# A chunk's row of maxima by eight transfers instead of TensorE products and ScalarE copies

## Chip, cores and metric

The kernel runs on the eight NeuronCores of one Trainium2 chip, each core working on its own share of the output with no exchange between cores. The metric is the device time in microseconds (us) of the slowest core.

## What is computed

Four layers in sequence on an input of 2 x 64 channels x 96 x 96 pixels. Cut to what matters:

```python
# layer 0: attention over all N = 9216 pixels, C = 64
f = einsum('bnc,bcm->bnm', theta(x), phi(x));  attn = softmax(f, axis=-1)
x = batch_norm(conv1x1(einsum('bnm,bmc->bnc', attn, g(x)))) + x
# layer 1: per-pixel 3x3 filters, leaky relu, a 1-D convolution of 9 taps, + x
# layer 2: attention again, with queries and keys of 8 channels, values of 32
s = einsum('bki,bkj->bij', f, g);  A = softmax(s, axis=-1)
x = gamma * conv1x1(einsum('bcj,bij->bci', h, A)) + x
# layer 3: group norm, gates, two gated scans (along the width, along the height), + x
```

A softmax needs the maximum over the 9216 keys of each query. How it reaches the scores is what this change is about.

## The kernel before

**Chunks and tiles.** Each attention is split into 18 chunks (LCH) of 512 queries (QC). Chunks are numbered cg = 0 to 17 for the first attention and 18 to 35 for the second. A chunk runs over 72 tiles of 128 keys (TILES), two tiles to a pair, so 36 pairs p (PAIRS) to a chunk. For each tile TensorE makes the scores of two tiles ahead (SAHEAD) into one of three PSUM banks (L1199 in the first attention, three fp16 products per half there and four in the first three tiles of a chunk; L1268 in the second, one product per half), ScalarE takes the exponential (L794), and TensorE multiplies it with the values (L1158). In the first attention VectorE and GpSimd also add up the exponentials for the denominators (L1569, L628).

**Maxima ahead of time.** While chunk cg runs, TensorE also makes the products for the maxima of the next chunks (maxima_of, L1139), one unit per tile: units e = 1 and e = 0 of pair p belong to step v = p + 8 (AHEAD) of chunk cg + 1, from p = 28 on to the first steps of cg + 2. VectorE reduces them to one number per query (L1593). For three in four units of the first attention ScalarE first takes the positive part (L847) and VectorE reduces both in one instruction (L1584). The last unit of a chunk is made in pair 27, and in pair 28 VectorE reduces a chunk's partial maxima to four columns mx (L1605 in the first attention, L1607 and L1608 in the second). In the first attention ScalarE scales them to fp16 in mx16 at pair 30 (L836, MAXIMA_AT). The four columns hold one query per partition: column qt, partition k is query 128 qt + k.

**From columns to a row.** The scores are a product of keys and queries, so the maximum is subtracted by one more row of the contraction: the keys' side holds the constant 128 in partitions 0 and 64, the queries' side the maximum of each query, negative and divided by 128. In the first attention that row lies in QS (two buffers, chosen by cg % 2), multiplied with KS, as the last product of each of a chunk's first three tiles. In the second it is row 0 and row 64 of the query tile QA itself. To turn four columns into a row, max_row issues eight TensorE products (L1110) of a broadcast column with an fp16 identity, at pair 31 or 30 (ROW_AT), which puts the row on all partitions of a PSUM bank. ScalarE then copies it, negated, in pair 32 or 31 (SHIFT_AT): all 128 partitions into QS (L831) in the first attention, partitions 0 and 64 into QA in two instructions (L895) in the second. The first score of a new chunk waits for this (scores_begin), two tiles before the old chunk ends.

**The first chunk** of each attention has no chunk before it. Its maxima come from first_pass, in which TensorE, ScalarE and VectorE go over all keys (L1122, L785, L1523 to L1539). In the first attention the row, then the queries of the second chunk (L1100) and a small bias product (L1253) follow on TensorE before the scores. In the second, the scores follow the row at once.

**Banks.** Everything TensorE makes beside scores and values shares three PSUM banks (RING). ring_order() writes down the order of all claims ("max" units, "queries", "row", "den", "spread", "bias"). ring_places() gives each claim, in that order, the bank whose "until" is smallest, and raises that "until" to the current turn plus the claim's HOLDS value (3 for most, 5 for queries, 4 for row; doubled for the queries of each attention's third chunk). A claim waits until the previous owner of its bank is done: for a "max" unit its reduction, for "queries" the semaphore q_ready, which VectorE raises after the remainder of the rounded queries (L1489). "queries" for chunk cg + 2 is claimed after tile 0 of chunk cg, and VectorE makes the remainder in pair 1, after that pair's maxima.

**Queues.** TensorE, VectorE, ScalarE and GpSimd each work through a fixed order of instructions. SyncE issues the image loads, six key transfers (L558), two halo transfers for layer 1 (L562, L563) and the four output transfers (L567).

Of the kernel before, what the change touches and what calls it, by code (L numbers as in the profile page):

```python
# [15 lines left out]
P = 128  # L16
# [44 lines left out]
ROUND_AT, ROW_AT, SHIFT_AT, JOIN_AT = 1, (31, 30), (32, 31), 2  # L61
# [7 lines left out]
HOLDS = {"max": 3, "queries": 5, "row": 4, "den": 3, "spread": 4, "bias": 3}  # L69
# [13 lines left out]
VT = 64  # L83

# [60 lines left out]
def ring_order():  # L145


    for att in range(2):
        base, end = att * LCH, (att + 1) * LCH
        yield "queries", base  # L150
        yield "row", base
# [3 lines left out]
        for cg in range(base, end):  # L155
            for p in range(PAIRS):
                for e in (1, 0):
                    for to, v in steps_at(cg, p):
                        yield "max", to, v, e
                    if p == 0 and e == 1 and cg + 2 < end:  # L160
                        yield "queries", cg + 2
                if cg > base:
                    if p == DENOMINATOR_AT[att]:
                        yield "den", cg - 1
                    if p == SPREAD_AT[att]:
                        yield "spread", cg - 1
                if p == ROW_AT[att] and cg + 1 < end:
                    yield "row", cg + 1
# [177 lines left out]
def conv_seq(nc, image, params, out):  # L346
    ctx = ExitStack()
    with ctx:
# [51 lines left out]
        ident16 = sb("ident16", [P, P], F16)  # L400
# [92 lines left out]
        ident_ready = sem("ident_ready")  # L493
        mrow_ready = sem("mrow_ready")
# [50 lines left out]

        @block.sync
        def _(sp):
# [22 lines left out]
        def side(i):  # L570
            return slice(C * i, C * i + C)

        def wait(eng, semaphore, value):


            if not isinstance(value, int) or value > 0:
                eng.wait_ge(semaphore, value)


        @block.gpsimd  # L580
        def _(pool):
            pool.memset(KS[:, :], 0.0).then_inc(zeroed, 1)
# [156 lines left out]
        def _(act):  # L739
# [24 lines left out]
            def take_ident():  # L764


                act.wait_ge(rest_loaded, 16)
                act.activation(ident16[:, :], ident, ACT.Copy).then_inc(ident_ready, 1)

# [51 lines left out]
            def attend0():  # L821
# [27 lines left out]
                take_ident()  # L849
                round_queries(0)  # L850
                first_pass(0)
                shift(0)
                round_queries(1)
                for cg in range(LCH):
                    for i in range(TILES):
# [18 lines left out]
                        if p == SHIFT_AT[0] and cg < LCH - 1:  # L874
                            shift(cg + 1)
# [6 lines left out]
            def attend1():  # L882
# [17 lines left out]
                shift(LCH)  # L900
                round_queries(LCH + 1)
                for cg in range(LCH, 2 * LCH):
                    for i in range(TILES):
# [9 lines left out]
                        if i == 2 * SHIFT_AT[1] + 1 and cg < 2 * LCH - 1:  # L913
                            shift(cg + 1)
# [133 lines left out]
        def _(pe):  # L1048
# [27 lines left out]
            def freed(key):  # L1076
# [7 lines left out]
                return {"queries": (q_ready, cg + 1), "den": (rcol_ready, cg + 1), "row": (shift_ready, cg + 1),  # L1084
# [94 lines left out]
            def attend0():  # L1179
# [35 lines left out]
                def chunk(cg, first, last):  # L1215
                    for i in range(TILES):
# [24 lines left out]
                        if p == ROW_AT[0] and not last:  # L1241
                            max_row(cg + 1)
# [6 lines left out]
                pe.wait_ge(ident_ready, 1)  # L1249
                pe.wait_ge(zeroed, 3)  # L1250
                max_row(0)
# [10 lines left out]
            def attend1():  # L1262
# [19 lines left out]
                def chunk(cg, first, last):  # L1282
                    begin = cg * TILES
                    for i in range(TILES):
# [13 lines left out]
                        if t == 1 and p == ROW_AT[1] and not last:  # L1298
                            max_row(cg + 1)
# [5 lines left out]
                max_row(LCH)  # L1305
# [141 lines left out]
        def _(dve):  # L1447
# [68 lines left out]
            def first_pass(att):  # L1516


                for kk in range(KCH // 2):
                    for s in range(2):  # L1520
# [10 lines left out]
                        if kk == KCH // 2 - 1:  # L1531
                            if s == 0:
                                wait(dve, mrow_ready, att * LCH)
# [3 lines left out]
                dve.tensor_scalar(mx16[:, 0:QT:2], mx[:, 0:QT:2], 1.0 / SHIFT_SCALE, None, ALU.mult)  # L1537
                dve.wait_ge(rm_step, 2 * (att + 1))
                dve.tensor_copy(mx16[:, 1:QT:2], rmx[:, :]).then_inc(max_final, 1)  # L1539
# [56 lines left out]
            def final_max(cg):  # L1596
# [6 lines left out]
                dve.wait_ge(mrow_ready, cg)  # L1603
# [4 lines left out]
                dve.tensor_scalar(mx16[:, :], mx[:, :], 1.0 / SHIFT_SCALE, None, ALU.mult).then_inc(max_final, 1)  # L1608
# [292 lines left out]
```

## Time and profile before

| | |
|---|---|
| median of 3 runs | 2498.67 us (2498.2 to 2499.79) |
| profiled execution | 2500.65 us, span of its slowest core (core 5) 2498.8 us |
| spans of the eight cores | 2492.9 to 2498.8 us, granted TensorE clock 0.964 to 0.966 |
| first attention, running chunks | about 144 to 1276 us |
| layer 1 | about 1276 to 1460 us |
| second attention, running chunks | about 1580 to 2402 us |
| busy over the span | TensorE 94%, VectorE 87%, ScalarE 76%, GpSimd 52% |

The span is the time from the first to the last instruction of a core; the profiled execution's own time lies 1.85 us above it. PE is TensorE, PEld its weight loads, DVE VectorE, ACT ScalarE, POOL GpSimd, SPq the queue of SyncE. L with a number is a line of the kernel. A matmul's record is longer than the distance between the starts of two of them, since they are pipelined: read the starts.

### The profile page before, as it was taken

What the parts mean: (1) busy time and instruction counts of PE and PEld (TensorE: products, weight loads), DVE (VectorE), ACT (ScalarE), POOL (GpSimd) and SP (SyncE); (2) the same over time, 40 slices, a digit from 0 to 9 for tenths busy, and PEclk for the clock granted to TensorE, in tenths of its full rate; (3) what the DMA queues carried; (4) which work ended last, traced back from release to release, by engine and by line L of the source; (5) the groups of instructions that cost most, each with busy time, mean ns of one, the idle gap of its engine ahead of it and who ended that gap; (6) DMA issues with size and microseconds to landing.
All of it is one profiled execution on the core that took longest, in us unless ns stands there. A gap on an engine that the chain in (4) does not pass through costs nothing. (4 is left out here: it accounts for less than half of the span.)

```text
span 2498.8 us, 89332 instructions; the slowest of 8 cores (2492.9 to 2498.8 us)
## 1 busy us (share of the span) xinstructions
PE 2336.4 (94%) x38823; PEld 1495.4 (60%) x38823; DVE 2185.9 (87%) x3633; ACT 1909.9 (76%) x3461; POOL 1289.2 (52%) x866
## 2 busy tenths in 40 slices
PE   5899999999999999999995877999999999999997
PEld 2456666666666666666763543666666666666666
DVE  6899999999999999999996968999999999999952
ACT  4677888888888878887772335888888888888894
POOL 5479999999999999999993730000000000000000
PEclk7899999999999999999996996999999999999997
DMA  3000000000000000000000000000000000000000
GB/s 98 2 3 2 3 3 3 3 3 3 3 2 3 2 3 3 2 3 3 2 3 1 1 1 1 2 2 2 3 3 2 3 3 2 3 2 3 2 2 11
DMA packets 2201, 12.45 MB, mean 5 GB/s; under 512 B 400, under 2 KB 912, under 8 KB 1680
## 3 DMA queue, kind: packets, MB, share of 16 engines
q8 instruction: 305, 5.00, 0.8%
q1 hardware_dynamic: 1520, 5.26, 0.8%
q10 hardware_dynamic: 288, 1.47, 0.2%
q14 instruction: 88, 0.72, 0.1%
HBM read 3.83 MB, written 0.59 MB: 2 GB/s over the span
## 5 line engine op out<-in xcount | busy, mean ns | idle before, releaser
L1158 PE MATMUL ps<-probs,arena 64*64 64x256 f32 x20736 | 1854.9, 377 | 2.8 <-ACT obuf L775 2.8
L794 ACT ACTIVATE probs<-ps 128x512 f32<-128x512 f32 x2592 | 1506.7, 601 | 258.1 <-PE ps L1199 137.8
L1158 PEld LDWEIGHTS ps<-probs,arena 64*64 64x64 f32 x20736 | 978.3, 133 | 345.9 <-issue 18.9
L1593 DVE TENSOR_REDUCE mxp<-ps 128x1 f32<-128x512 f32 x1632 | 1054.4, 687 | 53.7 <-PE ps L1139 52.1
L1139 PE MATMUL ps<-arena,QA 64*64 64x512 f16 x5032 | 941.9, 375 | 36.9 <-DVE mxp L1593 16.4
L1199 PE MATMUL ps<-QA,arena 64*64 64x512 f16 x5184 | 795.7, 380 | 1.4 <-ACT probs L794 0.3
L1569 DVE TENSOR_TENSOR acc<-acc,probs 128x432 f32<-128x432 f32 (+1 forms) x612 | 615.8, 1006 | 3.3
L628 POOL TENSOR_TENSOR acc_odd<-acc_odd,probs 128x592 f32<-128x592 f32 (+1 forms) x288 | 501.3, 1741 | 45.8 <-ACT probs L794 45.0
L628 POOL TENSOR_TENSOR acc<-acc,probs 128x592 f32<-128x592 f32 (+1 forms) x288 | 491.7, 1707 | 45.8 <-ACT probs L794 41.1
L1268 PE MATMUL ps<-QA,arena 64*64 64x512 f16 x2592 | 496.3, 379 | 3.5 <-ACT probs L794 2.2
L1199 PE MATMUL ps<-QB,arena 64*64 64x512 f16 x2592 | 495.2, 377 | 0.0
L1139 PEld LDWEIGHTS ps<-arena,QA 64*64 64x64 f16 x5032 | 279.9, 106 | 200.6 <-DVE mxp L1593 61.8
L654 POOL TENSOR_TENSOR obuf<-obuf 128x256 f32<-128x256 f32 x36 | 31.9, 886 | 647.6 <-issue 524.3
L1584 DVE CUSTOM_DVE_ANT_0 pos<-ps,pos 128x512 f32<-128x512 f32 x408 | 278.6, 684 | 92.4 <-PE ps L1139 54.9
L1199 PEld LDWEIGHTS ps<-QA,arena 64*64 64x64 f16 x5184 | 286.2, 107 | 84.9 <-ACT probs L794 8.8
L847 ACT ACTIVATE pos<-ps 128x512 f32<-128x512 f32 x408 | 243.1, 596 | 26.9 <-PE ps L1139 26.6
L1268 PEld LDWEIGHTS ps<-QA,arena 64*64 64x64 f16 x2592 | 144.1, 107 | 70.4 <-ACT probs L794 20.5
L1199 PEld LDWEIGHTS ps<-QB,arena 64*64 64x64 f16 x2592 | 144.9, 107 | 37.8 <-issue 0.4
L660 POOL TENSOR_TENSOR quotient<-quotient 128x256 f32<-128x256 f32 x36 | 32.6, 906 | 221.4 <-ACT quotient L807 221.4
L647 POOL TENSOR_TENSOR X<-X,tmp 64x512 f32<-64x512 f32 x34 | 47.6, 1400 | 80.7 <-ACT tmp L817 79.3
L1356 PE MATMUL ps<-arena,conv_w 128*128 128x384 f16 x324 | 71.1, 337 | 5.0 <-POOL arena L707 5.0
L700 POOL TENSOR_TENSOR probs<-probs 128x384 f32<-128x384 f32 x60 | 63.0, 1051 | 22.4 <-DVE probs L1785 15.8
(192 smaller groups left out, 1304.9 us busy)
## 6 DMA issues: line engine op xcount, KB each, us to landing
X<-image SPq DMA_DIRECT2D x3, 768.0 KB, 14.5
KX<-arena SPq DMA_DIRECT2D x4, 384.0 KB, 4.4
par<-params ACTq DMA_DIRECT2D x1, 1200.5 KB, 14.7
out_dram<-arena SPq DMA_DIRECT2D x4, 144.0 KB, 2.0
KX<-arena SPq DMA_DIRECT2D x1, 352.0 KB, 3.5
KX<-arena SPq DMA_DIRECT2D x1, 320.0 KB, 4.5
par<-params ACTq DMA_DIRECT2D x1, 235.5 KB, 8.8
arena<-X SPq DMA_DIRECT2D x2, 24.0 KB, 1.8
```

Source lines behind the costliest of these rows:

```text
L628: pool.tensor_tensor(sums, probs[:, (n - 2) % SLOTS, cols_here] if p < 4 else sums, probs[:, n % SLOTS, cols_here], ALU.add).then_inc(acc_ ...
L700: pool.tensor_tensor(accg[j], prg[0] if t == 1 else accg[j], prg[t], ALU.add).then_inc(accg_ready, 1)
L794: act.activation(tprobs[:, g % TSLOTS, :], ps[:, SBANKS[g % len(SBANKS)], :], ACT.Exp).then_inc(tile_probs, 1)
L847: act.activation(pos[:, n % 2, :], bank_of("max", cg, v, 1), ACT.Relu).then_inc(positive, 1)
L1139: pe.matmul(bank[side(half), at(start, n)], QA[side(e), to % QBUF, at(qt * P + C * half, C)], keys[side(e), at(first, n)], start=True, sto ...
L1158: mm = pe.matmul(ps[side(half), SUMS[r], 0:QC // 2], VX[side(r), i, :], tprobs[side(r), g % TSLOTS, at(half * QC // 2, QC // 2)], start=i ...
L1199: mm = pe.matmul(ps[side(half), SBANKS[g % len(SBANKS)], :], keys[side(t), tile], queries[side(t), :], start=i < FRESH_TILES and n == 0, s ...
L1268: pe.matmul(ps[side(half), SBANKS[g % len(SBANKS)], :], KH[side(t), at(p * KT + C * half, C)], QA[side(t), cg % QBUF, :], start=True, stop ...
L1356: mm = pe.matmul(ps[:, 6 + j, 0:CW], conv_w[:, part, t * P:(t + 1) * P], a[:, at(k * RC, RC), t:t + W], start=t == 0 and part == 0 and a i ...
L1569: dve.tensor_tensor(acc[:, cg % 2, cols_here], so_far, probs[:, n % SLOTS, cols_here], ALU.add).then_inc(acc_v, 2 if p == 1 else 1)
L1584: dve.tensor_tensor_reduce(pos[:, n % 2, :], bank_of("max", cg, v, 0), pos[:, n % 2, :], 1.0, LOWEST, ALU.add, ALU.max, mxp[:, cg % 2, qt, ...
L1593: dve.tensor_reduce(mxp[:, cg % 2, qt, at(HV * kc + e, 1)], bank_of("max", cg, v, e), AX.X, ALU.max).then_inc(max_taken[b], 1)
```

## The change

The row is written by DMA. The maxima are negated when they are scaled to fp16 (on VectorE or ScalarE). SyncE then issues, for each chunk, eight transfers: for each of partitions 0 and 64 and each of the four columns, 128 partitions x 1 element of mx16 go to 128 neighbouring elements of one partition of QS or QA. The identity in fp16, max_row, both shift functions of ScalarE and the claim "row" of the ring are gone. GpSimd clears QS once at its start. Waits that named the row's products or copies (scores_begin, the last reduction of a chunk, the first pass) now name the transfers.

```diff
-HOLDS = {"max": 3, "queries": 5, "row": 4, "den": 3, "spread": 4, "bias": 3}
+HOLDS = {"max": 3, "queries": 5, "den": 3, "spread": 4, "bias": 3}
+SHIFTED = 16 * HV * QT
 ...
-        yield "row", base
 ...
-                if p == ROW_AT[att] and cg + 1 < end:
-                    yield "row", cg + 1
 ...
         @block.sync
 ...
+            def shift(cg):
+                sp.wait_ge(max_final, cg + 1)
+                if cg < LCH:
+                    sp.wait_ge(qs_zeroed, 1)
+                    wait(sp, tile_scores, 2 * TILES * (cg - 1))
+                else:
+                    sp.wait_ge(q_ready, cg + 1)
+                rows = QS[:, cg % HV, :] if cg < LCH else QA[:, cg % QBUF, :]
+                for i in range(HV):
+                    r = C * i + SHIFT_ROW
+                    for qt in range(QT):
+                        sp.dma_start(rows[r:r + 1, qt * P:(qt + 1) * P], mx16[:, qt:qt + 1]).then_inc(shift_ready, 16)
+
+            for cg in range(LCH):
+                shift(cg)
             sp.wait_ge(chunk_out, LCH - 1)
             sp.wait_ge(l1_zero, 2)
 ...
+            for cg in range(LCH, 2 * LCH):
+                shift(cg)
 ...
         @block.gpsimd
+            pool.memset(QS[:, :, :], 0.0).then_inc(qs_zeroed, 1)
 ...
-                def shift(cg):
-                    act.wait_ge(mrow_ready, cg + 1)
-                    act.activation(QS[:, cg % HV, :], bank_of("row", cg), ACT.Copy, scale=-1.0).then_inc(shift_ready, 1)
 ...
-                    act.activation(mx16[:, :], mx[:, :], ACT.Copy, scale=1.0 / SHIFT_SCALE).then_inc(max_final, 1)
+                    act.activation(mx16[:, :], mx[:, :], ACT.Copy, scale=-1.0 / SHIFT_SCALE).then_inc(max_final, 1)
 ...
-                def shift(cg):
-                    act.wait_ge(mrow_ready, cg + 1)
-                    for row in (SHIFT_ROW, SHIFT_ROW + C):
-                        ins = act.activation(QA[row:row + 1, cg % QBUF, :], bank_of("row", cg)[row:row + 1, :], ACT.Copy, scale=-1.0)
-                    ins.then_inc(shift_ready, 1)
 ...
-            def max_row(cg):
-                pe.wait_ge(max_final, cg + 1)
-                bank = claim("row", cg)
-                for qt in range(QT):
-                    for i in range(HV):
-                        mm = pe.matmul(bank[side(i), qt * P:(qt + 1) * P], mx16[:, qt:qt + 1].broadcast_to([P, C]), ident16[:, :],
-                                       start=True, stop=True)
-                mm.then_inc(mrow_ready, 1)
 ...
-                    pe.wait_ge(shift_ready, g // TILES + 1)
+                    pe.wait_ge(shift_ready, SHIFTED * (g // TILES + 1))
 ...
-                dve.tensor_copy(mx16[:, 1:QT:2], rmx[:, :]).then_inc(max_final, 1)
+                dve.tensor_scalar(mx16[:, 1:QT:2], rmx[:, :], -1.0, None, ALU.mult).then_inc(max_final, 1)
 ...
-                dve.wait_ge(mrow_ready, cg)
+                dve.wait_ge(shift_ready, SHIFTED * cg)
```

## Rows read from the trace of the kernel before

**Rows 1.** Busy us of each engine by stretch, granted clock, DMA share.

```profile
core 5: us, PE busy (x) PEld busy (x) DVE busy (x) ACT busy (x) POOL busy (x), PEclk, DMA share, GB/s
144.00:1276.00 1132.00, 1114.62 (x19896) 730.45 (x19888) 1043.60 (x1798) 910.82 (x1691) 1035.98 (x629) 1.00 0.01 3
...
1580.00:2402.00 822.00, 806.39 (x14480) 503.22 (x14474) 767.12 (x1217) 717.06 (x1265) 43.53 (x48) 1.00 0.01 2
```

**Rows 2.** Timeline of PE around the row, first attention: start us, us, instruction.

```profile
418.02 0.38 PE L1139 MATMUL ps<-arena,QA 64*64 64x512 f16 x2
...
418.85 0.41 PE L1139 MATMUL ps<-arena,QA 64*64 64x512 f16 x2
...
419.84 0.41 PE L1110 MATMUL ps<-ident,mx 128*64 128x128 f16 x8
...
420.68 0.40 PE L1139 MATMUL ps<-arena,QA 64*64 64x512 f16 x2
```

**Rows 3.** Timeline of PE and DVE, third pair of a chunk, first attention.

```profile
431.42 0.38 PE L1139 MATMUL ps<-arena,QA 64*64 64x512 f16 x1
...
432.30 0.38 PE L1139 MATMUL ps<-arena,QA 64*64 64x512 f16 x2
...
433.48 0.40 PE L1139 MATMUL ps<-arena,QA 64*64 64x512 f16 x2
...
432.69 0.74 DVE L1489 SCALAR_TENSOR_TENSOR QB<-ps,par,QA 128x512 f16<-128x512 f32 x1
```

**Rows 4.** Timeline of PE around the row, second attention.

```profile
1788.14 0.38 PE L1139 MATMUL ps<-arena,QA 64*64 64x512 f16 x2
...
1788.78 0.38 PE L1139 MATMUL ps<-arena,QA 64*64 64x512 f16 x2
...
1791.22 0.40 PE L1139 MATMUL ps<-arena,QA 64*64 64x512 f16 x2
```

**Rows 5.** The row's products by source line: ns min/median/max, first and last start.

```profile
L1110 PE MATMUL ps<-ident,mx x288: 219/219/316, 69.9 to 2404.7; 128*64 128x128 f16 x144
```

**Rows 6.** Timeline of POOL at its start; idle before it in brackets.

```profile
23.19 1.00 POOL L600 TENSOR_TENSOR dsum<-arena,KX 128x384 f32<-128x384 f32 x1 [21.19 <-DMA KX<-arena]
```

**Rows 7.** Timeline of PE and DVE, third pair of a chunk, second attention.

```profile
1801.18 0.40 PE L1139 MATMUL ps<-arena,QA 64*64 64x512 f16 x2 [0.89 <-DVE QA L1489]
...
1798.45 2.02 DVE L1593 TENSOR_REDUCE mxp<-ps 128x1 f32<-128x512 f32 x3 [0.83 <-PE ps L1139]
```

**Rows 8.** SyncE's issues, and the DMA view of 1284 to 1287 us.

```profile
0.74 1.34 SPq L550 DMA_DIRECT2D X<-image  x3
...
1284.67 0.58 SPq L563 DMA_DIRECT2D arena<-X  x1
...
q1 hardware_dynamic: 160, 0.05, 6.7%
...
arena<-X SPq DMA_DIRECT2D x2, 24.0 KB, 1.8
```

**Rows 9.** Timeline of ACT and PE, first attention: maxima final, next chunk's first score.

```profile
416.19 0.21 ACT L836 ACTIVATE mx<-mx 128x4 f16<-128x4 f32 x1
...
425.67 0.38 PE L1199 MATMUL ps<-QA,arena 64*64 64x512 f16 x2
```

**Rows 10.** Timeline of DVE and PE, the same in the second attention.

```profile
1786.46 0.17 DVE L1608 TENSOR_SCALAR mx<-mx 128x4 f16<-128x4 f32 x1
...
1795.11 0.38 PE L1268 MATMUL ps<-QA,arena 64*64 64x512 f16 x2
```

**Rows 11.** Timeline at both starts, and the stretch view of 80 to 86 us.

```profile
69.58 0.16 DVE L1539 CAST mx<-rmx 128x2 f16<-128x2 f32 x1
...
72.87 1.09 PE L1199 MATMUL ps<-QA,arena 64*64 64x512 f16 x8
...
1525.29 0.17 DVE L1539 CAST mx<-rmx 128x2 f16<-128x2 f32 x1
...
1527.43 1.06 PE L1268 MATMUL ps<-QA,arena 64*64 64x512 f16 x6 [1.29 <-ACT QA L895]
...
80.00:86.00 6.00, 5.75 (x78) 3.06 (x72) 3.59 (x10) 3.98 (x8) 1.44 (x1) 0.83 0.00 0
```

More of the change, by code:

```diff
@@ L60 @@
 DENOMINATOR_AT, RECIPROCAL_AT, SPREAD_AT, COPY_AT, BIAS_AT = (7, 4), (8, 5), (9, 7), (10, 8), (15, 12)
-ROUND_AT, ROW_AT, SHIFT_AT, JOIN_AT = 1, (31, 30), (32, 31), 2
+ROUND_AT, JOIN_AT = 1, 2
 SBANKS = (0, 1, 2)
@@ L399, in conv_seq @@
         mx16 = sb("mx16", [P, QT], F16)
-        ident16 = sb("ident16", [P, P], F16)
         def col(name, lo=0, hi=P):
@@ L492, in conv_seq @@
         kx_zeroed = sem("kx_zeroed")
-        ident_ready = sem("ident_ready")
-        mrow_ready = sem("mrow_ready")
+        qs_zeroed = sem("qs_zeroed")
         shift_ready = sem("shift_ready")
@@ L543, in conv_seq, with side, wait @@
         block = ctx.enter_context(nc.Block())
+        def side(i):
+            return slice(C * i, C * i + C)
+        def wait(eng, semaphore, value):
+            if not isinstance(value, int) or value > 0:
+                eng.wait_ge(semaphore, value)
         @block.sync
@@ L568, in _ @@
             sp.wait_ge(stored, 16 * OUTS)
[L570 to L577, printed above, removed]
         @block.gpsimd
         def _(pool):
+            pool.memset(QS[:, :, :], 0.0).then_inc(qs_zeroed, 1)
             pool.memset(KS[:, :], 0.0).then_inc(zeroed, 1)
@@ L847, in positive_differences @@
                     act.activation(pos[:, n % 2, :], bank_of("max", cg, v, 1), ACT.Relu).then_inc(positive, 1)
-                take_ident()
                 round_queries(0)
                 first_pass(0)
-                shift(0)
                 round_queries(1)
@@ L873, in attend0 @@
                             scale_maxima(cg + 1)
-                        if p == SHIFT_AT[0] and cg < LCH - 1:
-                            shift(cg + 1)
                         if cg == LCH - 1 and p == CONV_HI_AT:
@@ L888, in round_queries @@
                     act.activation(QA[:, cg % QBUF, :], bank_of("queries", cg), ACT.Identity, scale=col("q_lo"), bias=col("q2_lo")).then_inc(q_hi, 1)
-                def shift(cg):
-                    act.wait_ge(mrow_ready, cg + 1)
-                    for row in (SHIFT_ROW, SHIFT_ROW + C):
-                        ins = act.activation(QA[row:row + 1, cg % QBUF, :], bank_of("row", cg)[row:row + 1, :], ACT.Copy, scale=-1.0)
-                    ins.then_inc(shift_ready, 1)
                 round_queries(LCH)
                 first_pass(1)
-                shift(LCH)
                 round_queries(LCH + 1)
@@ L912, in attend1 @@
                             scale_and_bias(cg - 1)
-                        if i == 2 * SHIFT_AT[1] + 1 and cg < 2 * LCH - 1:
-                            shift(cg + 1)
                 take_o(2 * LCH - 1)
@@ L1083, in freed @@
                     return max_taken[ring[key][0]], ring[key][2]
-                return {"queries": (q_ready, cg + 1), "den": (rcol_ready, cg + 1), "row": (shift_ready, cg + 1),
+                return {"queries": (q_ready, cg + 1), "den": (rcol_ready, cg + 1),
                         "spread": (out_taken, cg + 1), "bias": (sbc_taken, 1)}[kind]
@@ L1240, in chunk @@
                                 project_out_and_spread(cg - 1)
-                        if p == ROW_AT[0] and not last:
-                            max_row(cg + 1)
                 pe.wait_ge(proj_taken, NCH + 2)
@@ L1297, in chunk @@
                                 project_out_and_spread(cg - 1)
-                        if t == 1 and p == ROW_AT[1] and not last:
-                            max_row(cg + 1)
                 pe.wait_ge(proj_taken, 2 * NCH + 2)
@@ L1304, in attend1 @@
                 first_pass(1)
-                max_row(LCH)
                 for g in range(SAHEAD):
@@ L1532, in first_pass @@
                             if s == 0:
-                                wait(dve, mrow_ready, att * LCH)
+                                wait(dve, shift_ready, SHIFTED * att * LCH)
                             dve.wait_ge(fm_used, first_unit(att, kk, 1, s) + 3)
@@ L1536, in first_pass @@
                 link(dve.tensor_reduce(mx[:, 0:QT:2], mxf[:, :, :], AX.X, ALU.max))
-                dve.tensor_scalar(mx16[:, 0:QT:2], mx[:, 0:QT:2], 1.0 / SHIFT_SCALE, None, ALU.mult)
+                dve.tensor_scalar(mx16[:, 0:QT:2], mx[:, 0:QT:2], -1.0 / SHIFT_SCALE, None, ALU.mult)
                 dve.wait_ge(rm_step, 2 * (att + 1))
-                dve.tensor_copy(mx16[:, 1:QT:2], rmx[:, :]).then_inc(max_final, 1)
+                dve.tensor_scalar(mx16[:, 1:QT:2], rmx[:, :], -1.0, None, ALU.mult).then_inc(max_final, 1)
             def finish_last(att):
@@ L1607, in final_max @@
                 link(dve.tensor_reduce(mx[:, :], mxp[:, cg % 2], AX.X, ALU.max))
-                dve.tensor_scalar(mx16[:, :], mx[:, :], 1.0 / SHIFT_SCALE, None, ALU.mult).then_inc(max_final, 1)
+                dve.tensor_scalar(mx16[:, :], mx[:, :], -1.0 / SHIFT_SCALE, None, ALU.mult).then_inc(max_final, 1)
             def maxima(cg, p):
```

5 lines of the change are left out of this document (removed).

## The prediction

> **What bounds the kernel now.** I read the busy shares by stage first. Both attention stages (144 to 1276 us, 1580 to 2402 us) run TensorE at 98% busy and at full clock, VectorE at 92 to 93%, ScalarE at 80 to 87%, GpSimd at 92% in the first and nearly idle in the second [rows 1]. A busy TensorE alone proves nothing, so I then read its timeline. In the first attention the maxima products (L1139) come once per tile, 0.83 to 0.88 us apart when nothing else is in the way [rows 2, 3]; in the second they come every 0.64 us [rows 4], 0.65 with rounding over more of them. These are the paces at which TensorE's own products fill the tile, 72 tiles to a chunk. What makes a chunk longer than 72 such tiles is what is inserted between tiles, so a thing removed from TensorE there is worth what it displaces.
>
> **Removed: the row products.** L1110 has 288 products, eight for each of 36 chunks, first at 69.9 and last at 2404.7 us [rows 5]. Two of the 36 rows belong to the first chunk of each attention and are treated under the starts; 17 and 17 lie in running chunks. In the first attention the products of one row start at 419.84 and take 0.41 us together, but the maxima products around them are 1.83 us apart (418.85 to 420.68) where the gap before is 0.83 [rows 2]. With a pace of 0.86 the row displaces 0.97 us: its own time, the change of array shape before and after, and a wait for a bank that VectorE had not yet emptied. Without the row's claim the next unit reuses a bank one turn older, which VectorE has emptied, so I count the wait as gone too. 17 x 0.97 = 16.5 us. In the second attention three gaps span the row, 1788.78 to 1791.22, 2.44 us where three at 0.65 cost 1.94 [rows 4]: 0.50 us, 17 x 0.50 = 8.5 us. Together 25.0 us. The bound from below is the 0.41 us that the eight products occupy: 34 x 0.41 = 13.9 us.
>
> The Trainium skill, page TensorEngine Tiling (Array Packing), section Key Properties, says that a change of tiling mode drains TensorE. The trace agrees as far as the displaced time (0.97 and 0.50 us) is above the 0.41 us of the products; by the products alone the gain would be 13.9 us, with drains 25.0 us.
>
> ScalarE's copies of the row, and the two copies of one partition in the second attention, lie between exponentials on an engine that is 80 to 87% busy, and nothing is credited for them. The negation rides in instructions that exist already. GpSimd's clearing of QS comes at its very start, after which GpSimd waits 21.19 us for the keys' transfer [rows 6]: nothing, as long as it is shorter than that.
>
> **Moved by the removal: the banks.** The planner gives each key the bank with the smallest due turn, so dropping "row" reassigns all that follow. I worked the order through with and without it. Nearly everywhere a key still takes the bank used three turns ago. One place changes in each attention, the third pair of a chunk, where one of two units must reuse the bank of "queries", free only when VectorE has made the remainder (L1489). In the first attention the second unit waits today, in chunks 2 to 15 it becomes the first; in the second attention (chunks 19 to 33) it is the other way round. The remainder ends at 432.69 + 0.74 = 433.43 and the waiting product starts at 433.48, with its predecessor at 432.30 [rows 3]. If that predecessor waits instead, everything from it on is one tile later, 0.86 us: 14 x 0.86 = +12.1 us. In the second attention TensorE sits idle 0.89 us for the remainder [rows 7]; moved one tile later it has 0.65 us of other work first: 15 x 0.65 = -9.8 us. Net +2.3 us; bounds 0 in either place, so -9.8 to +12.1.
>
> **Added: eight transfers on SyncE's queue.** The trace has no transfer of 2-byte elements. Nearest rows: three loads of 128 partitions issue in 1.34 us (0.45 each), a 64-row halo transfer takes 0.58 us to issue, and one lands 1.8 us after its issue [rows 8]. The two halo transfers are 160 packets, 128 rows and 32 closing ones, so each ran on 16 engines; 6.7% of 16 engines over 3 us is 3.2 us, 20 ns a packet [rows 8]. A new transfer has 128 elements, eight or nine packets to an engine, 0.18 us, less than its issue. So issue sets the pace: 0.1 + 7 x 0.52 + 1.8 = 5.5 us from the maxima to the last landing. From below 7 x 0.45 + 1.7 = 4.9; from above, spread, 7 x 0.63 + 1.9 = 6.3; not spread, see the first rival.
>
> What hides it: in the first attention the maxima are final at 416.19 + 0.21 = 416.40 and the first product that waits for the row, tile 0 of the next chunk, starts at 425.67 [rows 9], 9.27 us later, 8.3 once the row's 0.97 is gone. In the second 1786.63 to 1795.11 [rows 10], 8.48 us, then 8.0. Both exceed 5.5 with 2.5 us left, so in 34 chunks the transfers cost nothing; beyond 8 us each chunk pays the excess on TensorE, with ScalarE's exponentials queued behind. SyncE's queue carries nothing else here: the loads and key transfers are issued before, the halo transfers wait for a chunk's output that comes in the last chunk of the first attention (1284 us), behind the last shift of it, and the outputs are at the end. The added wait of VectorE's last reduction is for transfers of the chunk before.
>
> **The two starts** have no cover. First attention: maxima at 69.74, scores at 72.87 today, behind row, queries and a bias product [rows 11]. Afterwards these run during the first pass's tail, and the scores begin at 69.74 + 5.5 = 75.2: +2.4 us. Second: 1525.46 to 1527.43 today [rows 11], then 1530.96: +3.5 us. TensorE's granted clock in these places is the lower level (1.2 GHz) and rises only after it has worked again (mean 0.83 in 80 to 86 us) [rows 11]; a longer pause puts this off, +1 us in all. Starts +6.9 us, bounds +5 (4.9 us chains) to +10 (6.3 and 2 us of clock each).
>
> **Sum.** -25.0 + 2.3 + 6.9 = -15.8 us against the profiled execution's 2500.65 us (span 2498.8 and 1.85 around it): 2484.9. That execution is 2.0 us above the median of the three runs, 2498.67, so 2483 on the runs' scale, -0.6%. The measurement can tell about 0.2%, 5 us. The forecast's own range: best -25.0 - 9.8 + 5 = -29.8 (2469), worst -13.9 + 2.3 + 10 = -1.6 (2497).
>
> **Rivals.**
> First, the transfers are late, the other sign. One mechanism: a transfer from 128 partitions to one row takes longer than 0.9 us of queue, by issue or because its packets go to one engine. Against it: 64 and 128 rows issue at about the same pace [rows 8]. For it: no row with 2-byte elements. It decides where the chain passes 8 us; the gain of 15.8 is eaten at 8.4 us (34 x 0.3 + 2 x 2.9). With 1.15 us each the chain is 0.1 + 7 x 1.15 + 1.8 = 9.95: 34 x 1.8 + 2 x 4.45 - 15.8 = +54, 2553 us. All on one engine, 129 x 20 ns = 2.6 us each, chain 0.1 + 8 x 2.6 + 1.3 = 22.2 us, 34 x 14.05 + 33.4 - 15.8 = +495, 2994 us. Chance 0.14.
>
> The Trainium skill, page DMA: Bandwidth & Descriptors, section Rules for kernel authors, says that a non-contiguous last dimension lowers to one descriptor per element, and advises against transposing by a rearranged plain transfer (it gives a factor of 19). No run here shows such a transfer; by that rule it is this rival's case, and it is why I do not put it below 0.14.
>
> Second, TensorE's gain is not passed on: VectorE, 92 to 93% busy, or GpSimd, 92%, sets the chunk. For it: the units after the row wait for VectorE today (part of the 0.97). Against: in the second attention VectorE itself waits 0.83 us for TensorE's maxima products in the same place [rows 7], and both engines have 7 to 8% of their stage unused. Then the 25.0 falls to the bound of 13.9 or to nothing: 2494, or 2508 when nothing is left (+2.3 + 6.9). Chance 0.12, of which 0.08 lands within 5 us of no change and 0.02 on either side.
>
> Third, the banks move less than I count: the first attention's wait does not grow. Then -27.9, 2471 us; it lies in the forecast's range and has a part of its chance.
>
> **Chances.** Forecast with the third rival 0.74, late transfers 0.14, absorbed 0.12. Faster 0.76, within 0.2% 0.08, slower 0.16. The range takes the forecast's own, 2469 to 2497, and the absorbed case up to 2502; late transfers stay outside.
>
> **What would show it.** Right: TensorE's maxima products 0.86 us apart through the place of the row, and 0.65 in the second attention; SyncE issuing 272 plus 16 transfers some 0.5 us apart; the first score of a chunk not waiting for a DMA; a 1.2 us wait on L1489 one tile earlier in the first attention, and a shorter one in the second. Wrong: a wait of scores on the QS or QA transfer in each chunk, issue rows above 0.9 us, or a chunk of the first attention that is not shorter although the row is gone.

## The result and the profile after

The changed kernel takes 2712.8 us where the forecast said 2483 and its range ended at 2502. Against the kernel before on the same chip (2498.2 to 2500.9 us) the ratio is 1.0859, 95% interval 1.0837 to 1.088: about 214 us slower. The first rival came true, at a price between its two (2553 and 2994). In the profiled execution cores 4 to 7 ran at a lower granted clock (0.84) than cores 0 to 3 (0.93), which happens now and then with every kernel here and makes it slower, so everything here is read on core 0: span 2697.5 us, against 2495.3 us of the same core before. The lines have moved: scores are L1179 (first attention) and L1244 (second), maxima products L1119, the remainder L1462, the transfers L581.

The stretch view of core 0, columns as in [rows 1]:

```profile
144.00:1276.00 1132.00, 1055.63 (x18176) 677.96 (x18172) 962.25 (x1688) 830.96 (x1549) 942.07 (x578) 0.96 0.02 2
1580.00:2402.00 822.00, 733.07 (x12049) 446.22 (x12052) 681.13 (x1078) 610.48 (x1048) 34.13 (x38) 0.92 0.02 2
```

TensorE is down from 98% busy to 93 and 89%, and its clock is no longer full. The waits of TensorE name the cause (engine, line, what it waited for: us in all, times, longest):

```profile
PE ps L1244 <- DMA QA<-mx: 82.7, 18, 16.8
PE ps L1179 <- DMA QS<-mx: 71.0, 18, 15.5
```

The source view of L581 and of L1179 (ns min/median/max of one instruction, first and last start):

```profile
L581 SPq DMA_DIRECT2D QS<-mx x144: 468/602/1811, 67.5 to 1341.3; - x144
L581 SPq DMA_DIRECT2D QA<-mx x144: 468/601/1747, 1628.7 to 2599.9; - x144
...
DMA to landing us min/median/max: 2.7/6.0/7.7
```

```profile
L1179 PE MATMUL ps<-QS,KS x108: 376/631/631, 80.8 to 1352.8; 64*64 64x512 f16 x108
```

All 36 chunks wait. A transfer issues in 0.60 us and lands 6.0 us later in the median; [rows 8] had given 1.8. (All transfers of a chain count up one semaphore, and the view tells their landings apart only by that count. The last landing of a chain is certain, and the argument goes by it.) The row's products of each chunk (L1179 with KS) take 631 ns in the median where 376 is the least: they come just after the pause, at half clock. One chunk change of the first attention, timeline of ACT, SyncE and PE:

```profile
665.97 0.20 ACT L842 ACTIVATE mx<-mx 128x4 f16<-128x4 f32 x1
666.20 5.91 SPq L581 DMA_DIRECT2D QS<-mx  x8
...
668.63 0.41 PE L1119 MATMUL ps<-arena,QA 64*64 64x512 f16 x2
...
669.53 0.38 PE L1119 MATMUL ps<-arena,QA 64*64 64x512 f16 x2
...
670.45 0.40 PE L1119 MATMUL ps<-arena,QA 64*64 64x512 f16 x2
...
674.15 0.38 PE L1179 MATMUL ps<-QB,arena 64*64 64x512 f16 x2
678.31 0.63 PE L1179 MATMUL ps<-QA,arena 64*64 64x512 f16 x2 [3.35 <-DMA QS<-mx]
...
686.15 0.40 PE L1119 MATMUL ps<-arena,QA 64*64 64x512 f16 x2
687.07 0.38 PE L1119 MATMUL ps<-arena,QA 64*64 64x512 f16 x2
688.93 0.40 PE L1119 MATMUL ps<-arena,QA 64*64 64x512 f16 x2 [0.84 <-DVE QB L1462]
```

The stretches around it:

```profile
660.00:674.00 14.00, 14.00 (x262) 9.20 (x258) 14.00 (x27) 11.75 (x23) 14.00 (x9) 1.00 0.06 3
678.00:684.00 6.00, 5.69 (x54) 2.99 (x56) 1.90 (x3) 1.68 (x3) 2.98 (x3) 0.50 0.01 3
684.00:690.00 6.00, 5.16 (x80) 3.04 (x78) 2.58 (x6) 4.32 (x9) 2.08 (x2) 0.98 0.00 0
```

Read the timeline from the top. [Rows 2] have the row between 2.7 and 4.5 us after the scaling of the maxima, one gap of 1.83 us; in the same place there are now two gaps, 0.90 and 0.92: the removal works. The chain starts at 666.20 and releases TensorE at 678.31, 12.1 us. The next score would have been due at about 674.58, one step of 0.43 after 674.15: the cover is 8.4 us, as forecast from [rows 9], and the pause 3.7. Then the granted clock is 0.50, the lower level, for six microseconds. In the third pair two gaps of 0.92 and 1.86 us stand where [rows 3] have 0.88 and 1.18: the forecast loss at the banks.

The same in the second attention, timeline and then stretch (answers to [rows 7] and [rows 10]):

```profile
1806.78 0.17 DVE L1581 TENSOR_SCALAR mx<-mx 128x4 f16<-128x4 f32 x1
...
1806.98 5.57 SPq L581 DMA_DIRECT2D QA<-mx  x8
...
1814.29 0.38 PE L1244 MATMUL ps<-QA,arena 64*64 64x512 f16 x2
1819.00 0.63 PE L1244 MATMUL ps<-QA,arena 64*64 64x512 f16 x2 [3.90 <-DMA QA<-mx]
...
1827.64 0.40 PE L1119 MATMUL ps<-arena,QA 64*64 64x512 f16 x2 [0.25 <-DVE QA L1462]
```

```profile
1819.00:1824.00 5.00, 5.00 (x44) 2.47 (x47) 2.08 (x3) 1.99 (x4) 0.06 (x1) 0.50 0.01 3
```

Chain 12.0 us, cover 8.0 (next score due at 1814.93), pause 4.1; the wait for the remainder has fallen from 0.89 to 0.25 us.

From the starts of the value products of each pair (medians over a stage's steady chunks, core 0): in the first attention the row's pair 31 is 0.87 us shorter, pair 1 0.73 longer, pair 34 5.1 longer (the pause and the first of the slow clock), pair 35 1.4 longer (slow clock). Chunk: 68.6 to 75.0 us. In the second the row's pair 30 is 0.47 shorter, pair 1 0.7 shorter, pairs 34, 35 and 0 longer by 4.8, 1.0 and 0.3. Chunk: 51.4 to 56.3 us. Over the whole, up to the start of the last chunk: first start +8.7, 17 chunks +98.5 (a few of them took 73.2 to 73.8 us in place of 75.0), second start +9.2, 17 chunks +85.4, together +201.8 us of the span's 202.2.

### The profile page after: what moved, and what is told of

It reads as the page before. It is cut to its first block and busy times, and to the rows that moved or that the text cites. A ratio compares the mean times of both kernels' runs of the same rounds, so it can differ in the third digit from the quotient of the medians.

```text
span 2861.1 us, 88990 instructions; the slowest of 8 cores (2691.5 to 2861.1 us)
## 1 busy us (share of the span) xinstructions
PE 2633.6 (92%) x38535; PEld 1606.3 (56%) x38535; DVE 2163.9 (76%) x3633; ACT 1908.0 (67%) x3406; POOL 1230.8 (43%) x867
## 5 line engine op out<-in xcount | busy, mean ns | idle before, releaser
L1138 PE MATMUL ps<-probs,arena 64*64 64x256 f32 x20736 | 2089.3, 418 | 3.5 <-ACT obuf L787 3.4
L1138 PEld LDWEIGHTS ps<-probs,arena 64*64 64x64 f32 x20736 | 1072.5, 148 | 467.6 <-issue 30.2
L1566 DVE TENSOR_REDUCE mxp<-ps 128x1 f32<-128x512 f32 x1632 | 1103.9, 688 | 250.7 <-PE ps L1119 168.2
L1119 PE MATMUL ps<-arena,QA 64*64 64x512 f16 x5032 | 1034.3, 412 | 26.8 <-DVE mxp L1566 11.7
L1179 PE MATMUL ps<-QA,arena 64*64 64x512 f16 x5184 | 853.5, 407 | 59.0 <-DMA QS<-mx 58.6
L1244 PE MATMUL ps<-QA,arena 64*64 64x512 f16 x2592 | 565.1, 433 | 53.5 <-DMA QA<-mx 53.3
L1542 DVE TENSOR_TENSOR acc<-acc,probs 128x432 f32<-128x432 f32 (+1 forms) x612 | 549.6, 898 | 19.9 <-ACT probs L806 18.5
L1179 PE MATMUL ps<-QB,arena 64*64 64x512 f16 x2592 | 531.7, 406 | 0.0
L646 POOL TENSOR_TENSOR acc_odd<-acc_odd,probs 128x592 f32<-128x592 f32 (+1 forms) x288 | 467.8, 1624 | 99.5 <-ACT probs L806 98.0
L646 POOL TENSOR_TENSOR acc<-acc,probs 128x592 f32<-128x592 f32 (+1 forms) x288 | 467.2, 1622 | 94.4 <-ACT probs L806 90.9
L1119 PEld LDWEIGHTS ps<-arena,QA 64*64 64x64 f16 x5032 | 302.4, 116 | 200.1 <-DVE mxp L1566 43.9
L1179 PEld LDWEIGHTS ps<-QA,arena 64*64 64x64 f16 x5184 | 302.6, 113 | 170.4 <-DMA QS<-mx 67.0
L1244 PEld LDWEIGHTS ps<-QA,arena 64*64 64x64 f16 x2592 | 161.8, 120 | 129.5 <-DMA QA<-mx 62.8
L1179 PEld LDWEIGHTS ps<-QB,arena 64*64 64x64 f16 x2592 | 153.1, 113 | 51.1 <-issue 3.8
## 6 DMA issues: line engine op xcount, KB each, us to landing
X<-image SPq DMA_DIRECT2D x3, 768.0 KB, 13.6
```

The source lines that it names most:

```text
L646: pool.tensor_tensor(sums, probs[:, (n - 2) % SLOTS, cols_here] if p < 4 else sums, probs[:, n % SLOTS, cols_here], ALU.add).then_inc(acc_ ...
L1119: pe.matmul(bank[side(half), at(start, n)], QA[side(e), to % QBUF, at(qt * P + C * half, C)], keys[side(e), at(first, n)], start=True, sto ...
L1138: mm = pe.matmul(ps[side(half), SUMS[r], 0:QC // 2], VX[side(r), i, :], tprobs[side(r), g % TSLOTS, at(half * QC // 2, QC // 2)], start=i ...
L1179: mm = pe.matmul(ps[side(half), SBANKS[g % len(SBANKS)], :], keys[side(t), tile], queries[side(t), :], start=i < FRESH_TILES and n == 0, s ...
L1244: pe.matmul(ps[side(half), SBANKS[g % len(SBANKS)], :], KH[side(t), at(p * KT + C * half, C)], QA[side(t), cg % QBUF, :], start=True, stop ...
L1542: dve.tensor_tensor(acc[:, cg % 2, cols_here], so_far, probs[:, n % SLOTS, cols_here], ALU.add).then_inc(acc_v, 2 if p == 1 else 1)
```

## Experiments

Several explanations of the 6 us landing were open; the expectations name them by letters. W: the 2-byte elements written into one partition go in one after another, at about 10 ns each, however many engines bring them. The others put the cause elsewhere than at the destination. The DMA view of 666 to 679 us already spoke against a crowded engine:

```profile
q1 hardware_dynamic: 1152, 0.00, 4.8%
```

1152 packets for eight transfers are 144 each, 128 elements and 16 closing ones; 4.8% of 16 engines over 13 us, divided by 1152, is 9 ns a packet. The Trainium skill, page DMA: Bandwidth & Descriptors, section Rules for kernel authors, has one descriptor per element for such a pattern, and the trace agrees with its 128 data packets; the packets' own time, 0.08 us of an engine for each transfer, is not what takes 6 us. When the packets run says more. The changed kernel's chain at the start of the second attention is issued from 1628.68 us on; the DMA view of 1628 to 1634.7 us, then of 1634.7 to 1641:

```profile
q1 hardware_dynamic: 1152, 0.00, 9.2%
```

```profile
DMA packets 0, 0.00 MB, mean 0 GB/s; under 512 B 0, under 2 KB 0, under 8 KB 0
```

All packets of the eight transfers have run six microseconds after the first issue, and the last landing comes six microseconds later still: the wait lies behind the engines' packets.

In this section chains are read at the start of the second attention, where nothing covers them: the first issue, and the score released by the last landing. The changed kernel there:

```profile
1628.68 5.01 SPq L581 DMA_DIRECT2D QA<-mx  x8
...
1640.68 1.06 PE L1244 MATMUL ps<-QA,arena 64*64 64x512 f16 x6 [16.84 <-DMA QA<-mx]
```

```profile
L581 SPq DMA_DIRECT2D QA<-mx x8: 505/601/602, 1628.7 to 1633.1; - x8
```

12.0 us, of which the eighth transfer is issued after 4.4 (the second view, by source line: its two times are the first and the last issue).

**e1_ahead12: the same transfers, four pairs earlier.** Is lateness the whole loss?

```diff
-AHEAD = 8
+AHEAD = 12
-FOLD_AT, DIVIDE_AT, FINISH_AT, MAXIMA_AT = 4, 12, 17, 30
+FOLD_AT, DIVIDE_AT, FINISH_AT, MAXIMA_AT = 4, 12, 17, 26
```

> The changed kernel with every maximum made twelve pairs ahead instead of eight, and ScalarE's scaling at pair 26: the transfers get some 4 pairs (5 to 7 us) more cover. Theory A (the loss is only the wait for the row and TensorE's lower clock after it; the rest of my sum holds): waits of the scores for a DMA fall from 153.7 us on core 0 to the two starts, and the time to about 2500 - 25 + 2 + 15 for the starts = 2492 us, 2485 to 2500. Theory B (the transfers also slow the engines while they run, or the freed time is not passed on): waits gone, but the time stays above 2520 us.

Measured 2506.3 us, 206 under the changed kernel, beside 2499.7 to 2500.0 of the kernel before. That refutes theory B and lies above theory A's 2485 to 2500. Steady chunks 68.44 and 50.25 us. Waits on the transfers are left at the starts alone:

```profile
PE ps L1244 <- DMA QA<-mx: 17.9, 2, 16.7
PE ps L1179 <- DMA QS<-mx: 15.6, 1, 15.6
```

The landing is unchanged (median 6.1), and the granted clock is 1.00 over both stages' running chunks. So it is the chain's lateness that costs, and the clock's fall comes with the pause. What keeps it above the kernel before are the two starts (+9.4 and +12.9 us on core 0, where theory A had 15 in all); the 34 chunks give 15.2 us where theory A had 23.

**e2_alternate: the same eight transfers in another order,** partitions 0 and 64 in turn.

```diff
-                for i in range(HV):
-                    r = C * i + SHIFT_ROW
-                    for qt in range(QT):
+                for qt in range(QT):
+                    for i in range(HV):
+                        r = C * i + SHIFT_ROW
```

> The same eight transfers, in turn to partition 0 and partition 64 instead of four and four. Theory W (2-byte writes into one partition are taken one after another, about 10 ns each, whatever engine brings them): two partitions fill side by side, last landing 7 to 8 us after the first issue instead of 10.8, waits nearly gone, time 2490 to 2530 us. Theory E (each DMA engine takes its 2-byte elements slowly, 64 of them in 10 us, wherever they go) and theory I (issue on SyncE and a fixed latency): nothing changes, 2713 us.

Measured: lowest 2502.6 us, ratio to before 0.9996 (0.9945 to 1.0047). The source view's landings, and the timeline at the start:

```profile
DMA to landing us min/median/max: 2.6/3.0/3.9
```

```profile
1523.09 5.01 SPq L581 DMA_DIRECT2D QA<-mx  x8
...
1531.14 1.06 PE L1244 MATMUL ps<-QA,arena 64*64 64x512 f16 x6 [12.89 <-DMA QA<-mx]
```

The chain falls from 12.0 to 8.05 us with the same packets, bytes and issues, as W had it; theories E and I, which forecast no change, are refuted. The order in which the columns are read changed too; e8_neighbours below keeps this order of columns and is slow, so the destination is what counts. The last transfer is issued 4.4 us after the first (seven steps of 0.63) and lands some 3.6 us later, where the first of a chain takes 2.7: most of the queueing is gone, not all. The chain just reaches the cover: in the second attention 12 waits are left beside the start's, 20.3 - 12.9 = 7.4 us:

```profile
PE ps L1244 <- DMA QA<-mx: 20.3, 13, 12.9
```

**e3_contiguous: eight contiguous transfers of 256 B** from one row of zeros. The row of maxima is left out; the exponent is scaled by 1/64 so that it stays finite.

```diff
...
-                        sp.dma_start(rows[r:r + 1, qt * P:(qt + 1) * P], mx16[:, qt:qt + 1]).then_inc(shift_ready, 16)
+                        sp.dma_start(rows[r:r + 1, qt * P:(qt + 1) * P], flat[0:1, qt * P:(qt + 1) * P]).then_inc(shift_ready, 16)
...
```

> Eight transfers of the same 256 bytes to the same places, at the same points, but read from one partition, so contiguous on both sides. They carry zeros, not maxima, and the exponentials take 1/64 of the scores to stay finite, so the result is left out. Theories W and E (the element-wise form is what is slow): chain 0.1 + 7 x 0.6 + 1.8 = 6 us, hidden, time about 2485 us, which is my forecast. Theory I (eight issues on SyncE and their latency are slow whatever they carry): chain and time as in the changed kernel, 2713 us.

Measured 2485.7 us twice, ratio 0.9872 (0.9725 to 1.0019). The DMA view (KB each, us to landing), and the timeline at the start:

```profile
QS<-flat SPq DMA_DIRECT2D x144, 0.2 KB, 1.7
```

```profile
1523.92 4.96 SPq L582 DMA_DIRECT2D QA<-flat  x8
...
1530.06 1.06 PE L1246 MATMUL ps<-QA,arena 64*64 64x512 f16 x6 [10.98 <-DMA QA<-flat]
```

A landing of 1.7 us, near the 1.8 of [rows 8], but for a contiguous row, and a chain of 6.1: 4.4 of issue and 1.7. Source and element size changed together here, so which of them takes the one microsecond between 1.7 and 2.7 for a transfer with nothing ahead of it is not shown. This kernel is the forecast with a transfer of the kind it had priced: 2485.7 against 2483.

**e5_one_side: four transfers, partition 0 alone.** The row of partition 64 is left out, and the exponent scaled by 1/64.

```diff
-SHIFTED = 16 * HV * QT
+SHIFTED = 16 * QT
-                for i in range(HV):
+                for i in range(1):
...
```

> Only the four transfers to partition 0; the row of partition 64 is left out (it keeps the value it had), and the exponentials take 1/64 of the scores. Theories W and E: half the elements, last landing 5.5 to 6.5 us after the first issue, waits gone in running chunks, time about 2487 us. Theory I: 3 x 0.64 + 6.1 = 8.0 us, waits of some 0.3 us a chunk at the edge, time about 2497 us. The landing times tell these apart more than the time does.

Measured: lowest 2490.7 us, ratio 0.9861 (0.9764 to 0.9958). Core 4, source view and timeline:

```profile
DMA to landing us min/median/max: 2.7/4.5/5.7
```

```profile
1523.01 2.44 SPq L581 DMA_DIRECT2D QA<-mx  x4
...
1530.38 1.06 PE L1244 MATMUL ps<-QA,arena 64*64 64x512 f16 x6 [12.21 <-DMA QA<-mx]
```

Four transfers into one partition take 7.4 us, nearly what eight to two partitions in turn take. The first lands in 2.7, so each further one adds (7.4 - 2.7) / 3 = 1.6 us, 12 ns for each of 128 elements. Theory W had forecast 5.5 to 6.5 us and was too fast with 10 ns an element. The 7.4 lies nearer to theory I's 8.0, but by theory I every landing takes 6.1 us, and these grow from 2.7 to 5.7.

**e8_neighbours: in turn again, but to partitions 0 and 1.** The row of partition 64 is left out, the exponent scaled by 1/64. W in its narrow form (one partition) against G (a group of neighbouring partitions has one way in).

```diff
-                for i in range(HV):
-                    r = C * i + SHIFT_ROW
-                    for qt in range(QT):
+                for qt in range(QT):
+                    for i in range(HV):
+                        r = i + SHIFT_ROW
...
```

> Alternating transfers as before, but to partitions 0 and 1 instead of 0 and 64. The row of partition 64 is left out and partition 1 is overwritten with it, and the exponentials take 1/64 of the scores. Theory P (each partition takes its 2-byte writes one after another, two partitions side by side): landings of about 3.1 us as with 0 and 64. Theory G (the order holds for a group of neighbouring partitions that share a way in): landings of about 6 us as in the changed kernel, and its 2713 us.

Core 7, source view and timeline; it waits in all 36 chunks:

```profile
DMA to landing us min/median/max: 2.7/7.5/9.3
```

```profile
1686.54 4.91 SPq L581 DMA_DIRECT2D QA<-mx  x8
...
1700.09 1.06 PE L1244 MATMUL ps<-QA,arena 64*64 64x512 f16 x6 [18.38 <-DMA QA<-mx]
```

13.5 us: (13.5 - 2.7) / 7 = 1.5 us a transfer, the pace of e5_one_side with twice as many. Theory P, with landings of 3.1 us, is refuted, and with it W in its narrow form: partitions 0 and 1 share one way in. Theory G had that right, but its landings of about 6 us and its 2713 us were those of the changed kernel, where only four of the eight go in there. Turns helped between partitions 0 and 64 and not between 0 and 1; no other pair ran. The Trainium skill, page SBUF — State Buffer, section Door 1: The DMA port swizzle, puts partitions 0 to 3 on one DMA port and 64 to 67 on another; the trace agrees (8.05 us against 13.5). The Trainium skill, page SBUF — State Buffer, section "Can I just issue two DMAs to hit both halves?" puts two concurrent transfers, at partitions 0 and 64, at only 6% over a single one. For these element transfers eight in turn take 8.05 us and four to partition 0 alone 7.4, so twice the elements go in for 9% more time, and the measurement decides.

Two ways in, each taking 1.55 us for a transfer, explain two of the three chains, by estimates from these rows. In turn, the first transfer to partition 64 is issued 0.6 us after the first of all and three more follow it through the same way in: 0.6 + 2.7 + 3 x 1.55 = 7.95 us (measured 8.05). All through one: 2.7 + 7 x 1.55 = 13.6 (measured 13.5). Four and four, with the first to partition 64 issued at 2.5 us, would be done at 2.5 + 7.4 = 9.9, and the changed kernel takes 12.0. So 2.1 us of its chain are not explained by queues that leave each other alone; what holds the second four up behind the first four stays open.

**e0_changed_again** stood beside it, the changed kernel unaltered:

> The changed kernel as it is, for a second profile: 2713 us, a wait of the scores for a DMA in every chunk, 4 to 5 us long, last landings some 11 us after the first issue of a chunk.

Landings 6.1 and 5.8 us (median in the first and in the second attention), under the neighbours' 7.7 and 7.2. On that chip even the kernel before took 2630.8 us in the median, so of these whole times (2913.2 for e8_neighbours, 2799.6 for e0_changed_again, expected 2713) only the order counts.

**b3_alternate_ahead9: turns, and the row one unit earlier,** with the second attention's start rearranged.

```diff
-AHEAD = 8
+AHEAD = 9
-FOLD_AT, DIVIDE_AT, FINISH_AT, MAXIMA_AT = 4, 12, 17, 30
+FOLD_AT, DIVIDE_AT, FINISH_AT, MAXIMA_AT = 4, 12, 17, 29
...
                 first_pass(1)
+                pe.wait_ge(max_final, LCH + 1)
+                project_queries(1, LCH + 1)
                 for g in range(SAHEAD):
                     scores(LCH * TILES + g)
-                project_queries(1, LCH + 1)
```

> The changed kernel with three edits: transfers in turn to partitions 0 and 64, all maxima one pair earlier (nine pairs ahead, ScalarE's scaling at pair 29), and in the second attention the next queries' products before the first scores, in the pause. If the chain is 7.7 to 8.6 us as in the run with alternating transfers, one more pair (1.73 or 1.30 us) hides it: waits for a DMA only at the two starts, chunks of 68.4 and 50.25 us, time 2487 to 2493 us. If instead late landings go on showing in some chunks, 2495 us or more.

**b5_old_turns: b3, and the planner's old turns** for the first attention, where "row" takes a turn and no bank. It tests the bank term.

```diff
-HOLDS = {"max": 3, "queries": 5, "den": 3, "spread": 4, "bias": 3}
+HOLDS = {"max": 3, "queries": 5, "row": 4, "den": 3, "spread": 4, "bias": 3}
...
+                if p == (31, 30)[att] and cg + 1 < end and att == 0:
+                    yield "row", cg + 1
...
-        newest[b] = key
+        if key[0] != "row":
+            newest[b] = key
```

> The run beside it, and the planner still counts a turn for the row in the first attention without giving it a bank, so that the wait for the queries' remainder falls on the second unit of the third pair again, as before the change. Theory R (that wait, one tile earlier, costs the first attention 0.86 us in 14 chunks): pair 1 to 2 back from 2.8 to 2.0 us, 12 us less, 2476 to 2481 us. Theory N (the planner's order does not matter, the longer wait has another cause): no difference to the run beside it. A cost of the skipped turn itself (a bank reused after two turns in pair 31 or 32) would show as a longer pair there.

Measured on the same chip as e8_neighbours: 2622.4 and 2606.4 us. Both ran again elsewhere:

> The same kernel as b3_alternate_ahead9, on another chip, beside the kernel before. What is settled (W): transfers written to partitions 0 and 64 in turn land in about 3.1 us, the chain of a row is about 8 us, and with the row one unit earlier nothing of it is seen by TensorE. Then the steady chunks are those of e2_alternate or shorter (68.4 us in the first attention, 50.2 in the second), the sum is 17 x 0.1 + 17 x 1.2 = 22 us under the kernel before less about 5 at the two starts: about 2483 us against 2499, ratio 0.993. Rival (the remaining waits of e2 were not for the transfers but for the turn of the banks): the ratio stays at e2's 0.9996. Cores 4 and 5 of the earlier run had spans of 2511.7 at a clock of 0.952, which by the kernel before's spans at a like clock leaves both open.

> The same kernel as b5_old_turns on the same chip as b3_again: the planner goes on giving the row a turn in the first attention's chunks, with no bank taken by it. If the predicted bank term is right (the shifted turn costs 0.86 us at a product pair of the first attention and gains 0.65 in the second), keeping the old turn in the first attention alone gives back part of the 12 us: chunks of 67.9 to 68.2 us in place of 68.4, 5 to 8 us less than b3_again, so about 2476 to 2480 us, ratio 0.991 to 0.993. The single undisturbed cores of the earlier run (2477 to 2482) speak for it. Rival (the 16 us by which it was under b3 on the disturbed chip came from the clock): the same time as b3_again within 0.1%.

b3: 2492.3 and 2493.7 us. b5: 2484.2 us median, ratio to before 0.9912 (0.9867 to 0.9956), against 2498.2 to 2499.5 of the kernel before: about 15 us faster, the fastest kernel here that computes everything, though 4 to 8 us above its forecast of 2476 to 2480. b3 missed its 2483: to the start of the last chunk it is 6.7 us under the kernel before, of which the second attention gives 16.3, the starts take 4.9 and 3.8 (5 in all were expected), and the first attention takes 1.0. b5: second attention -15.7, starts +5.0 and +3.2, first attention -8.2. The third pair of a chunk, PE and DVE of b3_again, then of b5_again:

```profile
433.47 0.41 PE L1119 MATMUL ps<-arena,QA 64*64 64x512 f16 x2
434.59 0.75 DVE L1463 SCALAR_TENSOR_TENSOR QB<-ps,par,QA 128x512 f16<-128x512 f32 x1
435.39 0.40 PE L1119 MATMUL ps<-arena,QA 64*64 64x512 f16 x2 [0.85 <-DVE QB L1463]
```

```profile
431.92 0.38 PE L1122 MATMUL ps<-arena,QA 64*64 64x512 f16 x2
432.17 0.75 DVE L1466 SCALAR_TENSOR_TENSOR QB<-ps,par,QA 128x512 f16<-128x512 f32 x1
432.97 0.40 PE L1122 MATMUL ps<-arena,QA 64*64 64x512 f16 x2
```

The gap falls from 1.92 to 1.05 us, 0.87 of a term forecast as 0.86, so the order of the banks is what had cost it; the seventh pair gives 0.2 back. b5's transfers wait at the starts alone:

```profile
PE ps L1182 <- DMA QS<-mx: 11.5, 1, 11.5
PE ps L1247 <- DMA QA<-mx: 7.0, 2, 6.0
```

**c2_before_ahead9: a control,** the kernel before with its maxima one unit earlier.

```diff
-AHEAD = 8
+AHEAD = 9
```

> A control on b5: the kernel before, row products and copies and all, with its maxima one unit earlier (AHEAD 8 to 9) and nothing else. If b5's 15 us under the kernel before come from the row's work leaving TensorE, this control gains nothing: the row's products displace the same 0.97 and 0.50 us wherever the units lie, so the steady chunks stay at 68.6 and 51.4 us and the time within 0.2% of the kernel before. Rival: the order of the units alone is worth the gain, or part of it, by moving the wait for the remainder off the third pair; then chunks of the second attention come down towards 50.2 us and the time by up to 17 x 1.1 = 19 us.

Measured: ratio 0.9986 (0.9951 to 1.0022), second attention's chunks 51.26 and 51.53 us in turn, as before. The order of the units alone is worth nothing there; b5's second attention (50.12 and 50.38) is the row's and the banks' doing. In this run's first attention the granted clock was 0.87 (core 0, 144 to 1276 us), so for b5's 8.2 us there this control says nothing.

## Why the prediction was wrong

**The step that failed** is the transfer chain, "0.1 + 7 x 0.52 + 1.8 = 5.5 us", and in it the sentence "So issue sets the pace". Measured 12.0. Two terms were too small. Issue: 0.63 us from one transfer to the next, not 0.52, which makes 4.4 us for 3.6 (some steps are over 1 us). The landing of one transfer of 2-byte elements with nothing ahead of it: 2.7, not 1.8. These give 7.1 us. The other 4.9 us are a term that the prediction put at nothing: the queue behind the engines. It is 0 with contiguous rows (4.4 + 1.7 = 6.1, e3), 1.0 with turns (e2), 4.9 with four and four, and 6.4 with all eight to partitions 0 and 1 (e8). The prediction took the packets' time from the engines (20 ns each, nine to an engine, 0.18 us). The packets did take 9 ns on 16 engines and had all run by half of the chain; the place where they meet is not an engine. Its bound from above, 6.3 us for packets that are spread, was no bound, since it varied only the numbers of rows with wide elements.

**The rival** was in the right place ("the transfers are late"), with the right threshold (8 us; covers 8.4 and 8.0), but both of its ways, issue above 0.9 us and all packets on one engine, are refuted by the issue rows and the 16 engines. With the measured chain its own formula gives 34 x 3.85 + 2 x 6.5 - 15.8 = +128 us; measured +202 on core 0. What it lacked is the clock: each pause is followed by up to six microseconds at 0.50. By the pairs' lengths that is 6.5 - 3.7 = 2.8 us a chunk in the first attention and 6.1 - 4.1 = 2.0 in the second, 17 x 4.8 = 82 us, which brings the formula to 210. Its chance of 0.14 was too small for a price resting on a kind of transfer that no row showed.

**The steps that held.** The row's products: 0.87 and 0.47 us for a forecast 0.97 and 0.50. The banks: +0.73 for +0.86, -0.7 for -0.65, and b5 gives the first back. The cover: as said. VectorE and GpSimd as the new bound (second rival): refuted, the chunks of e3 are shorter by nearly all that was counted, 3.4 us over the first attention (forecast 16.5 - 12.1 = 4.4) and 18.1 over the second (8.5 + 9.8 = 18.3).

**The two starts** were too cheap: +6.9 us forecast, at most 10. They cost 4.6 and 4.6 in e3, whose chain is 6.1, and 8.7 and 9.2 in the changed kernel, which is the long chain once more.

**Open:** why a few chunks of the first attention lost less (73.2 to 73.8 us for 75.0), what at partition 0's way in takes 12 ns for an element, and why the second four transfers of a chain are held up by the first four (2.1 us).

## What to carry over

Price a DMA from the row of one with the same element size and the same spread over partitions on both sides; one with the same bytes is no bound. When many small writes meet in one partition, order them so that neighbours in the queue go to partitions that do not share a way in (here 0 and 64, and not 0 and 1), and put the chain's first issue as much earlier as the cover lacks. A pause of TensorE costs itself and the slow clock after it, so a chain that is 4 us late can cost 6 us or more.

## What the runs showed of the hardware

Elements of 2 B into partition 0, or into 0 and 1 in turn, go in at 12 ns each (e5, e8), although the engines' packets take 9 ns and 16 engines work. Into 0 and 64 in turn eight transfers take 8.05 us where four to 0 alone take 7.4 (e2, e5); in blocks of four and four they take 12.0. The packets of such a chain have all run 6 us after its first issue, and in the changed kernel the last landing comes 6 us later still. A transfer with nothing ahead of it lands in 2.7 us with 2-byte elements and in 1.7 as one contiguous 256-B row. SyncE issues either kind every 0.63 us, with single steps over 1 us.
